# One program block for the three stages of a mixture-of-experts and attention kernel

## The diff under test

All three stages become functions that allocate their tiles and return one function for each engine; a single block at the end calls the three in turn on each engine, so no barrier stands between stages. Tiles of different stages lie at the same addresses, and named waits (`rows_stored`, `sums_stored`, `turned_stored`, `tp_read`, `rows_added`, `yp_read`, `weights_read`, `next_ready`) guard them. In the last but one batch of tokens the weights of the first three experts are loaded; the slot table is loaded by GpSimd's queue behind the scatters; in the last batch the placement of tokens goes ahead of the gate products. The first attention group's q product follows expert 29's down product, its k product goes between expert 31's gate products and expert 30's down product, and the first v product follows that. The scores for the first group's maxima alternate with v, q and k products. The number of tiles and their sizes stay. Lines that are only shifted in are left out.

```diff
 tokens: sync
             def batch(n, i, u):
+            if not exists(n, 2) and exists(n, 1):
+                sp.wait_ge(split_lo, 2 * KT + 1)
+                next_loads(sp)
...
-            sp.wait_ge(y_stored, 16 * B)
-            sp.wait_ge(zeros_stored, 16 * B)
-            for c in range(2):
-                sp.wait_ge(xn_stored[c], 16 * (B // 2))
-                sp.wait_ge(xT_stored[c], 32 * (B // 2))
 tokens: gpsimd
-            pool.wait_ge(scattered, 16 * TT * K * B)
 tokens: vector
                 weigh(n)
+            if not exists(n, 1):
+                place_tokens(n)
                 hidden(0)
                 hid_low(0)
                 if exists(n, 1):
                     xlo(n + 1, d, 0)
-                place_tokens(n)
+                    place_tokens(n)
 tokens: tensor
+            if not exists(n, 1):
+                prefix(n)
                 pe.wait_ge(hid_done, MT * n)
                 gate_up(0)
...
+    def rows_stored(engine):
+        engine.wait_ge(scattered, 16 * TT * K * B)
+        for c in range(2):
+            engine.wait_ge(xn_stored[c], 16 * (B // 2))
+    def sums_stored(engine):
+        engine.wait_ge(y_stored, 16 * B)
+        engine.wait_ge(zeros_stored, 16 * B)
+    def turned_stored(engine):
+        for c in range(2):
+            engine.wait_ge(xT_stored[c], 32 * (B // 2))
+        engine.wait_ge(carried, B)
+        sums_stored(engine)
+        rows_stored(engine)
+    def tp_read(engine):
+        engine.wait_ge(y_copied, TT * B)
 experts: sync
-            sp.dma_start(slots[:], table.rearrange("(e s) c -> e (s c)", e=E)).then_inc(slots_loaded, 16)
-            for e in range(E):
-                load_gu(e)
-                load_dn(e)
-                load_next(sp, e - W_FROM)
-            for c in range(2):
-                sp.wait_ge(scattered[c], 32 * (E // 2))
-            wait_next(sp)
+    def first_loads(sp):
+        for e in range(NW):
+            load_gu(sp, e)
+            load_dn(sp, e)
+    def sync(sp):
+        turned_stored(sp)
+        for e in range(NW, E):
+            load_gu(sp, e)
+            load_dn(sp, e)
+            load_next(sp, e - W_FROM)
 experts: gpsimd
+        rows_stored(pool)
+        pool.dma_start(slots[:], table.rearrange("(e s) c -> e (s c)", e=E)).then_inc(slots_loaded, 16)
             pool.wait_ge(tokens_done, 1)
             for e in range(NX):
                 gather(e)
+        sums_stored(pool)
             for e in range(E):
                 if e + NX < E:
                     gather(e + NX)
+            if e == W_FROM + 2 * KT + 6:
+                ahead.gpsimd(pool, 0)
                 scatter(e)
+        weights_read(pool)
+        ahead.gpsimd(pool, 1)
 experts: tensor
                 if e + 1 < E:
                     gate_up(e + 1)
+            if e == E - 2:
+                ahead.tensor(pe, 1)
                 if e + 2 < E:
                     turn(e + 2)
                 down(e)
+            if e == E - 3:
+                pe.wait_ge(x_copied, E)
+                ahead.tensor(pe, 0)
+            if e == E - 2:
+                ahead.tensor(pe, 2)
...
+    def rows_added(engine):
+        for c in range(2):
+            engine.wait_ge(scattered[c], 32 * (E // 2))
+    def yp_read(engine):
+        engine.wait_ge(y_done, 2 * E)
+    def weights_read(engine):
+        engine.wait_ge(gu_done, E)
+        engine.wait_ge(dn_low, E)
 attention
+    def ahead_tensor(pe, n):
+        if n < 2:
+            next_ready(pe)
+            turned_product(pe, n, 0, n, 0)
+        else:
+            v_product(pe, 0, 0, 0, 1)
...
+        def next_ready(engine):
+            engine.wait_ge(w_low, 2 * KT)
+            engine.wait_ge(next_loaded, 16 * (2 + 4))
 attention: tensor
-            turned_product(0, 0, 0, 0)
-            turned_product(1, 0, 1, 0)
-            for s in range(TT):
-                v_product(0, s, s % 2, 1 + s // 2)
-            for h in range(GH):
-                for tp in range(NP if h < GH - 1 else 1):
-                    scores_for_max(0, 0, h, tp)
+        for s in range(1, TT):
+            v_product(pe, 0, s, s % 2, 1 + s // 2)
+            scores_for_max(0, 0, (s - 1) // 2, (s - 1) % 2)
+        scores_for_max(0, 0, 1, 1)
             turn_maxima(0, 0, 0, 3)
-            pe.wait_ge(ones_set, 4)
-            turned_product(0, 1, 1, 3)
-            turned_product(1, 1, 0, 4)
-            v_product(1, 0, 1, 4)
+        scores_for_max(0, 0, 2, 0)
+        turned_product(pe, 0, 1, 1, 3)
+        scores_for_max(0, 0, 2, 1)
+        turned_product(pe, 1, 1, 0, 4)
+        scores_for_max(0, 0, 3, 0)
+        v_product(pe, 1, 0, 1, 4)
+            pe.wait_ge(ones_set, 4)
+        yp_read(pe)
 kernel
+        block = keep.enter_context(nc.Block())
+        @block.tensor
+        def _(pe):
+            tokens_run.tensor(pe)
+            experts_run.tensor(pe)
+            attention_run.tensor(pe)
...
```

More of the change, by code:

```diff
@@ L2 @@
 from concourse import mybir
+from collections import namedtuple
 from contextlib import ExitStack
@@ new lines, in tokens_stage @@
+    ones = sb("ones", [P, P], BF16)
+    bias_row = sb("bias_row", [P, E])
+    slot_base = sb("slot_base", [P, E])
+    expert_no = sb("expert_no", [P, E])
+    lower_no = sb("lower_no", [P, NG, NG])
+    empty = sb("empty", [E, CAP, 2])
+    zero_rows = sb("zero_rows", [P, D])
+    carrier = sb("carrier", [P, 2])
+    rw_raw = sb("rw_raw", [P, KT, E])
+    rw_both = sb("rw_both", [P, KT, 3 * E], F32R)
+    lg_low = sb("lg_low", [E, S])
+    lg_sum = sb("lg_sum", [E, S])
+    xin = [sb(f"xin{i}", [P, TT, D]) for i in range(2)]
@@ new lines, in tokens_stage @@
+    xn = [sb(f"xn{i}", [P, TT, D]) for i in range(2)]
+    xT_hi = [sb(f"xT_hi{i}", [P, KT, S], F32R) for i in range(2)]
+    xT_lo = [sb(f"xT_lo{i}", [P, KT, S], F32R) for i in range(2)]
+    stats = sb("stats", [P, TT, 6])
+    mv = sb("mv", [P, TT, 2])
+    var_eps = sb("var_eps", [P, TT])
+    std = sb("std", [P, TT])
+    rstd = sb("rstd", [P, TT])
+    silu_g = sb("silu_g", [P, 2, S])
+    hid = sb("hid", [P, 2, S])
+    hid_hi = sb("hid_hi", [P, MT, S], F32R)
+    hid_lo = sb("hid_lo", [P, MT, S], F32R)
@@ new lines, in tokens_stage @@
+    gu = [pb(f"gu{i}", [P, 2, S]) for i in range(2)]
+    tp = pb("tp", [P, 2, S])
+    lgT = pb("lgT", [P, S])
+    lgpx = pb("lgpx", [P, 2 * TT + 1, E])
+    lg = lgpx[:, 0:TT, :]
+    px = lgpx[:, TT:2 * TT + 1, :]
+    consts_done = sem("a_consts")
+    table_set = sem("a_table_set")
+    x_loaded = [sem(f"a_x_loaded{i}") for i in range(2)]
+    xn_stored = [sem(f"a_xn_stored{i}") for i in range(2)]
+    xT_stored = [sem(f"a_xT_stored{i}") for i in range(2)]
+    y_stored = sem("a_y_stored")
@@ new lines, in tokens_stage @@
+    zeros_stored = sem("a_zeros_stored")
+    sw_loaded = [sem(f"a_sw_loaded{i}") for i in range(KT)]
+    dn_loaded = [sem(f"a_dn_loaded{i}") for i in range(KT)]
+    rw_loaded = sem("a_rw_loaded")
+    bias_loaded = sem("a_bias_loaded")
+    split_hi = sem("a_split_hi")
+    split_lo = sem("a_split_lo")
+    pool_set = sem("a_pool_set")
+    carried = sem("a_carried")
+    stat_step = sem("a_stat_step")
+    var_ready = sem("a_var_ready")
+    std_ready = sem("a_std_ready")
+    ln_done = sem("a_ln_done")
@@ new lines, in tokens_stage, with exists @@
+    silu_done = sem("a_silu_done")
+    hid_done = sem("a_hid_done")
+    hhi_done = sem("a_hhi_done")
+    hlo_done = sem("a_hlo_done")
+    down_done = sem("a_down_done")
+    y_copied = sem("a_y_copied")
+    x_v = x.rearrange("(b t p) d -> b p t d", p=P, t=TT)
+    xn_v = xn_rows[0:T, :].rearrange("(b t p) d -> b p t d", p=P, t=TT)
+    acc_v, acc2_v = (rows[0:T, :].rearrange("(b t p) d -> b p t d", p=P, t=TT) for rows in acc_rows)
+    def exists(n, ahead):
+        return not isinstance(n, int) or n + ahead < B
@@ new lines, in experts_stage @@
+    yp = pb("yp", [P, 2, D])
+    tpe = pb("tpe", [P, 2, 512])
+    slots_loaded = sem("e_slots_loaded")
+    slots_turned = sem("e_slots_turned")
+    tokens_done = sem("e_tokens_done")
+    shares_done = sem("e_shares_done")
+    gu_loaded = [sem(f"e_gu_loaded{i}") for i in range(NW)]
+    dn_loaded = [sem(f"e_dn_loaded{i}") for i in range(NW)]
+    gathered = [sem(f"e_gathered{i}") for i in range(NX)]
+    scattered = [sem(f"e_scattered{i}") for i in range(2)]
+    dn_high = sem("e_dn_high")
@@ new lines, in tensor, with turn, gate_up, down @@
+    def tensor(pe):
+        def turn(e):
+            pe.wait_ge(gathered[e % NX], 32 * (e // NX + 1))
+            if e > 0:
+                pe.wait_ge(x_copied, e)
+            for k in range(KT):
+                for h in range(2):
+                    at = (k % 2) * CAP + h * HALF
+                    last = pe.transpose(tpe[:, k // 2, at:at + HALF], xs[e % NX][:, h, k:D:KT], ident[0:HALF, 0:HALF])
+            last.then_inc(tr_done, 1)
+        def gate_up(e):
+            pe.wait_ge(gu_loaded[e % NW], 32 * (e // NW + 1))
+            pe.wait_ge(x_copied, e + 1)
+            if e >= 2:
```

(222 more changed lines are left out.)

2417 lines of the change are left out of this document (1080 added, 1337 removed).

## The computation

```python
xn = _layernorm(x)                       # 8 x 512 x 512
s = attn(xn)                             # 16 heads of 32: softmax(q k^T / sqrt(32)) v, then out_w, out_b
# expert layer: sigmoid router, best 3 of 8 groups, best 4 of 32 experts,
# at most ceil(1.25 * T / E) = 160 slots for each expert
Xp = x[slots_token].reshape(E, C, d)
Y = (silu(Xp @ W_gate) * (Xp @ W_up)) @ W_down
out = zeros.at[slots_token].add(Y * slots_w)
shared = (silu(x @ shared_gate.T) * (x @ shared_up.T)) @ shared_down.T
x = x + s * silu(out + shared)
```

## Where the time went without the edit

| | before |
|---|---|
| median of three runs (lowest, highest) | 1630.35 us (1627.73, 1631.82) |
| profiled execution: its own time, its span | 1617.09 us, 1615.4 us |
| busy over the span: TensorE, VectorE, ScalarE, GpSimd | 90%, 64%, 58%, 60% |
| 30 to 320 us (tokens): TensorE busy, granted clock, DMA share | 284.63 of 290 us, 0.99, 0.44 |
| 335 to 350 us | 1.11 of 15 us, 0.62, 0.61 |
| 350 to 370 us | 14.22 of 20 us, 0.77, 0.83 |
| 370 to 620 us (experts) | 232.78 of 250 us, 0.99, 0.97 |
| 640 to 660 us | 7.25 of 20 us, 0.66, 0.27 |
| 660 to 680 us | 12.41 of 20 us, 0.83, 0.46 |
| 760 to 1580 us (attention) | 778.71 of 820 us, 0.99, 0.47 |

### Profiler output for the unedited kernel

The page is one execution under the profiler, slowest core; times in us unless marked ns, Lnnn a source line. Parts: engine busy times, 40 slices in busy tenths (PEclk is TensorE's granted clock), DMA queues, the critical chain, the costliest instruction groups (busy, mean ns, idle before and its releaser), DMA issues.

```text
span 1615.4 us, 23449 instructions
## 1 busy us (share of the span) xinstructions
PE 1461.6 (90%) x7572; PEld 1171.5 (73%) x7572; DVE 1026.3 (64%) x1682; ACT 936.3 (58%) x1281; POOL 971.7 (60%) x589
## 2 busy tenths in 40 slices
PE   4999999959999998598999999999999999999974
PEld 3788888748778876376777777787777777777744
DVE  6767766502332222268788778788788787887782
ACT  2443343214454444157777777867778777777772
POOL 1433444444545555157778777687687687776783
PEclk9999999979999999699999999999999999999997
DMA  8355443259999996234625536354446346254432
GB/s 293 108 174 186 176 160 147 89 179 289 303 299 248 263 250 126 46 70 107 139 47 141 129 72 176 76 129 119 89 110 152 63 108 160 57 153 104 95 115 66
DMA packets 106335, 234.62 MB, mean 145 GB/s; under 512 B 19584, under 2 KB 20640, under 8 KB 101920
## 3 DMA queue, kind: packets, MB, share of 16 engines
q1 hardware_dynamic: 87344, 203.33, 43.2%
q0 software_dynamic: 18928, 30.48, 10.1%
HBM read 120.98 MB, written 61.97 MB: 113 GB/s over the span
## 4 chain that ended last, share of the span: by engine, by line
PE 35%; DVE 8%; DMA 6%; issue 5%; ACT 3%; SPq 2%; POOL 1%; DVEq 0%; POOLq 0%; ACTq 0%
PE pv L1500 8%; PE aux L1450 7%; PE mx L1478 5%; PE sc L1489 5%; PE aux L1513 4%; PE aux L1460 4%; DMA k_stack<-k_lo 3%; DVE neg_max L1301 3%; ACT probs L1186 2%; DVE p_hi L1308 2%; SPq L1089 1%; DMA q_stack<-q_hi 1%; DVE ctx_sum L1314 1%; POOL p_lo L1416 1%; DMA gate<-acc_rows 1%
## 5 line engine op out<-in xcount | busy, mean ns | idle before, releaser
L1416 POOL TENSOR_TENSOR p_lo<-probs,p_hi 128x1024 fp32r<-128x1024 f32 x256 | 622.2, 2434 | 252.8 <-DVE p_hi L1308 173.2
L1301 DVE TENSOR_REDUCE neg_max<-mx 128x2 f32<-128x1024 f32 x256 | 311.2, 1216 | 34.2 <-PE mx L1478 33.4
L1186 ACT ACTIVATE probs<-sc 128x1024 f32<-128x1024 f32 x256 | 261.8, 1023 | 114.9 <-PE sc L1489 110.1
L1500 PE MATMUL pv<-p_hi,v_cols 128*96 128x512 f32 x512 | 205.7, 402 | 7.6 <-POOL p_lo L1416 7.3
L1500 PE MATMUL pv<-p_lo,v_cols 128*96 128x512 f32 x512 | 203.8, 398 | 0.0
L1478 PE MATMUL mx<-k_stack,q_stack 96*128 96x512 f32 x512 | 167.4, 409 | 36.6 <-DVE neg_max L1301 19.5
L1308 DVE CAST p_hi<-probs 128x1024 fp32r<-128x1024 f32 x144 | 131.4, 912 | 94.3 <-ACT probs L1186 87.3
L1489 PE MATMUL sc<-q_stack,k_stack 98*128 98x512 f32 x512 | 168.1, 410 | 12.3 <-ACT probs L1186 8.0
L782 POOL DMA_INDIRECT acc_rows<-ys,tokens x64 | 91.3, 1426 | 122.8 <-ACT ys L838 106.1
L287 POOL DMA_INDIRECT slot_table<-entry,slot_no x128 | 127.0, 992 | 43.4 <-issue 43.4
L1478 PEld LDWEIGHTS mx<-k_stack,q_stack 96*128 96x128 f32 x512 | 94.6, 193 | 80.1 <-DVE neg_max L1301 31.5
(11 more groups left out here) (179 smaller groups left out, 3106.7 us busy)
## 6 DMA issues: line engine op xcount, KB each, us to landing
raw_gu<-in_W_gate_dram SPq DMA_DIRECT2D x32, 512.0 KB, 4.5
raw_gu<-in_W_up_dram SPq DMA_DIRECT2D x32, 512.0 KB, 6.0
raw_dn<-in_W_down_dram SPq DMA_DIRECT2D x32, 512.0 KB, 8.5
q_stack<-q_hi SPq DMA_DIRECT2D x128, 128.0 KB, 3.4
k_stack<-k_hi SPq DMA_DIRECT2D x128, 128.0 KB, 4.0
xT_hi<-xT SPq DMA_DIRECT2D x9, 1024.0 KB, 4.9
xT_lo<-xT SPq DMA_DIRECT2D x9, 1024.0 KB, 8.8
xin<-in_x_dram SPq DMA_DIRECT2D x8, 1024.0 KB, 8.4
```

Of the source, the lines that this page charges most:

```text
L1186: act.activation(probs[pair][:], sc[:], ACT.Exp, scale=SCALE).then_inc(exp_done, 1)
L1301: dve.tensor_reduce(neg_max[h // 2][:, h % 2, 2 * tp:2 * tp + 2], mx[:], AX.X, ALU.max, negate=True).then_inc(mx_read, 1)
L1416: pool.tensor_tensor(p_lo[pair][:], probs[pair][:], p_hi[pair][:].bitcast(F32), ALU.subtract).then_inc(plo_done, 1)
L1500: last = pe.matmul(pv[h % 2][0:VW, :], v_cols[c // 2][:, 2 * pair + n, (c % 2) * 2 + h // 2, first:first + 3, :] .rearrange("p b d -> p (b ...
```

## Measured

Change in run time: -2.8%.

| | before | after |
|---|---|---|
| median (lowest, highest) | 1630.61 us (1627.73, 1631.82), 4 runs | 1584.64 us (1579.64, 1589.06), 4 runs |
| profiled execution: its own time, its span | 1617.09 us, 1615.4 us | 1587.69 us, 1585.9 us |
| mean granted clock of TensorE over the span | 0.966 | 0.976 |

The ratio is 0.972, with a 95% interval of 0.9683 to 0.9756. The other three experiments ran on another chip, where the kernel before took 1625.28 us.

A forecast was written before the change was run, and what follows sets the result against it. TensorE was taken to set the pace nearly everywhere but stand still at two joints. Gains of 11 + 5 + 30 = 46 us from 1630.35 us gave 1584 us, range 1566 to 1604 us.

The forecast's parts named there:

- The second joint: Experts' end to attention's first scores: 37 us removed by earlier products and alternating rounds, 7 us still paid, 30 us gained.
- The first joint: Tokens to experts: earlier scatters, table not behind the store, gathers without weights' loads; first turn some 11 us sooner.
- The experts: Experts' stretch, DMA 97% busy: three experts' weights loaded earlier partly relieve TensorE's 17 us of gather waits, 5 us.
- The way to slower: Attention tiles' new addresses cost 0.3 us on each of 256 p_lo subtractions: 77 us back, 1661 us; chance of slower 0.04.
- 17 us for the gathers: Experts' gather waits: the range holds a gather gain between 0 and 17 us.

The follow-up runs named there:

- The other three experiments: The changed kernel with the second joint's old order (1598.06 us), the first joint's old order (1593.13 us), and both joints' old order (1605.96 us).

## Afterwards

### Why the time was predicted right, and which of its terms were not

**The main cause.** The change takes away time in which TensorE stood still or ran slowly at the two joints between the stages, and the second joint is the larger part. From the experts' last down product (their last matmul) to the first scores for the exponentials it took 54.6 us before and 20.9 us after. Of these 33.7 us, 7 us (two products of 2.7 us and one of 1.4) are paid among the experts instead: 26.7 us net.

The runs split the 33.7 us. In a kernel with the single block but with all work in the old order, the gap was 38.8 us. With one more wait in it, for the last expert's scatter to land before attention begins, it was 49.1 us, and the time went from 0.9886 to 0.9937 of the kernel before, 8.3 us. In the kernel before it was 54.6 us. So the old block end cost 10.3 us because it waited for a scatter that none of the next products needed, 7.3 us as standstill and 3 us as lower clock; the other 5.5 us are left for its own steps, of which the trace before shows one, 4.9 us between SyncE's last wait and the end of the block. The remaining 17.9 us, 10.9 us net of the moved products, are order: with the attention products moved back behind the experts and the maxima in one row, the changed kernel took 1598.06 us, 13.4 us more by medians of two sets. What paid is thus not one block as such, but a wait that fell away with the block end and an order in which the next stage gets going earlier.

**The second joint: 30 us forecast, 26.7 us traced.** The forecast took 37 us off a stretch of 61 us behind the experts' last product and charged 7 us for the moved products. The mechanism was right. Its size came near by two errors that partly cancel: 61 us ends at 703.11 us, the first scores in the chain of waits, but the first scores that ran start at 696.0 us, 7.1 us earlier; and what is left afterwards was put at 24 us and came out at 20.5 us, counted like the 61 us from the end of the last product.

**The first joint: 11 us forecast, 7.8 us traced.** Between TensorE's last product of the tokens and its first transposition of gathered rows the gap fell from 18.7 to 7.1 us, which is the forecast 11. But the step that the transposition comes some 11 us sooner took the tokens' end as fixed, and that came 3.8 us later. Some 3 us of this are in every kernel with the single block, also the one with all work in the old order (338.5 against 335.2 us): each batch takes 38.3 instead of 37.9 us. The gain is order, not the block end: with the single block and the old order the gap was 17.9 us. With table load, early weights and placement put back together the changed kernel took 1593.13 us, 8.5 us more by medians of two sets. The traces split the 11.6 us by the reasons that were given. Some 8.5 us are the earlier scatters and the table's load that no longer waits for the store: the slot table is turned 0.33 us behind the last product of the tokens and was turned 8.8 us behind it. Some 3.1 us are the first gather itself, from its issue to that transposition 5.1 us instead of 8.3 us. That it is quicker because no weights are in flight fits the kernels whose weights' loads were issued ahead of it (7.9 and 8.8 us), but no run shows it alone: with only the weights loaded late they came 3.4 us behind the gather, which took 5.1 us.

**The experts: 5 us forecast, not found.** The step from "DMA is 97% busy" to fewer waits for gathered rows when weights are loaded earlier failed. Behind the first one these waits sum to 17.7, 18.2 and 20.2 us in the three traces with early weights and to 16.3 to 19.7 us in the five without. Early weights let the first gate product start 2.8 us sooner (348.5 against 351.3 us), but by the last down product that is gone (643.8 and 648.3 us with them, 643.1 us without). Without them the kernel took 1589.38 us, 3.2 us more, which is within the intervals.

**The way to slower did not happen.** The attention tiles got new addresses, but from the first scores to the end it took 919.4 us before and 921.2 after, and GpSimd's subtraction that was feared to slow down (`p_lo`) took 2434 and 2431 ns.

**That the sum was met so closely is luck.** The forecast was 46 us and the medians differ by 46.0 us, but the terms measured 7.8, none and 26.7 us: 34.5 us. The spans of the two traces differ by 29.5 us only, the experts' stretch and the tail taking back the rest. The two traces are not typical runs. The profiled execution of the kernel before, 1617.09 us, was faster than every one of its 25 timed runs (1619.38 to 1637.0 us), and its granted clock, 0.966, is as high as the highest of the 21 of them whose clock is known (0.956 to 0.966); that of the changed kernel, 1587.69 us at 0.976, is one of the longer two of its four runs (1579.64 us at 0.982 to 1589.06 us at 0.976). Runs of one kernel are shorter where the granted clock is higher, roughly (the kernel before took 1619.38 us at 0.965 and 1631.4 us at 0.957 on one chip), so the traces pair a short run of the kernel before with a long one of the changed kernel. That the other 11.5 us of the medians lie there is argued and not shown. The stated range has a slip too: its lower end, 1566 us, is 6 us below what its reason gives, 17 us for the gathers in place of 5, which makes 1572 us.

### What to carry to other kernels

At a joint between stages, list for the next stage's first product what it truly needs, and wait for that alone: here a scatter whose sums are first read about 100 us later (749.6 us in the changed kernel) held TensorE for 7.3 us, in a run with that wait alone added, and cost 3 us more in clock. Then look at how long the next stage takes to get going (copies, transfers, rounds in which two engines take turns) and move its first products ahead of the joint, charging their own time against the gain. A busy share near 100% on the DMA engines does not say that loading earlier makes the stage shorter: here it did not, and the wait in front of the bottleneck engine has to be seen to shrink.

### What the runs showed of the hardware

The granted clock falls when TensorE stands still. These are stretches of 10 us in the kernel before and then in the changed kernel: busy us and count of TensorE's matmuls, its weight loads, VectorE, ScalarE and GpSimd; the last three numbers are the granted clock, the DMA share and GB/s.

```profile
340.00:350.00 10.00, 0.51 (x4) 0.38 (x4) 0.22 (x1) 0.22 (x1) 3.42 (x4) 0.50 0.64 237
350.00:360.00 10.00, 5.11 (x26) 4.92 (x27) 1.23 (x1) 1.65 (x2) 5.14 (x5) 0.55 1.03 322
360.00:370.00 10.00, 9.12 (x67) 8.75 (x67) 2.69 (x4) 3.38 (x6) 0.00 (x0) 1.00 0.63 213
```

```profile
340.00:350.00 10.00, 2.91 (x14) 2.73 (x15) 0.87 (x2) 1.94 (x4) 6.88 (x7) 0.69 0.62 204
350.00:360.00 10.00, 9.12 (x54) 8.99 (x53) 1.70 (x4) 2.45 (x4) 1.28 (x1) 0.80 0.42 139
360.00:370.00 10.00, 10.00 (x68) 9.03 (x68) 3.18 (x4) 3.81 (x6) 2.17 (x2) 1.00 0.75 266
```

At the first joint of the kernel before, with a gap of 18.7 us, the clock was at its lower level, 1.2 GHz (0.50). In the changed kernel, with a gap of 7.1 us, it still fell for a part (0.69 and 0.80): the first expert's 32 gate and up matmuls took 7.36 us and those of a late expert 4.35 us (`630.15 4.35 PE gup L906 x32` in the chain of waits), so this restart cost 3.0 us. The Trainium skill says in "TensorE: Matmul & The Clock Gate", Part 1, that the throttled state is the default and that activity releases it; the trace of the kernel before agrees, with 0.50 at 340 to 350 us, where TensorE was busy for 0.51 us, and 1.00 from 360 us.

The kernel with the single block and all work in the old order, and the same kernel with a wait added at the second joint, run the same instructions up to there, yet the stretch from the experts' first gate product to their last down product was 281.6 us in one and 293.0 us in the other, on two chips. From 370 to 640 us the granted clock was 1.00 in the first and 0.97 in the second, and the waits for gathered rows behind the first were 16.3 and 19.7 us. Two traces of the changed kernel itself have 295.4 and 299.7 us there. Effects of a few us in this stretch can't be read from one trace.

The same matmul took slightly longer in the single block, and a batch of tokens 38.3 instead of 37.9 us. In the kernel before and in the changed one, from 112 to 303 us, by line, tiles, shapes and count, with busy us and mean ns, the rows are `L631 PE MATMUL gu<-xT_hi,sw_lo 128*128 128x512 f32 x162 | 63.1, 390 | 0.0` and `L617 PE MATMUL gu<-xT_hi,sw_lo 128*128 128x512 f32 x160 | 63.2, 395 | 0.0`. These tiles moved to other addresses with the change; that the addresses are the reason was not tried.
